# One layer with ternary weights on 8 cores: the scale of W_down summed in the first pass, and the down projection's weights loaded in pieces of half the width

## The diff under test

The sums over `W_down` move into the first pass, beside those over `W_up` and `W_gate`, with a third 1 MB buffer and the loads on ScalarE's queue; the `ps_r` matmuls are emitted ahead of that pass and their copy to `rbf` moves from ScalarE to VectorE. The steps in A block 0 go. In the B parts `wdn` is loaded for two column tiles at a time (256 columns, 512 KB) where it was four (512 columns, 1 MB), still in two buffers.

```diff
+    W("tensor", ("ufm", ut_v), ("wbq", v_wb), ("vv", v_gfe))
...
+    W("vector", ("tv", v_r))
+    v_rbf = OP("vector", "vv", lambda e: e.tensor_copy(out=rbf[:], in_=ps_r[0:64, :]))
+    wsl = [wstd[0], wstd[1], wstd2x]
     for k in range(EC):
...
+        for kind in range(2):
+            j = 2 * k + kind
+            b = j % 3
+            sl = wsl[b]
+            if kind == 0:
+                W("gpsimd", wfree[b])
+                wq3[b] = DMA("gpsimd", sn, sl[:],
+                             wg_in[128 * (k // 4):128 * (k // 4 + 1),
+                                   2048 * (k % 4):2048 * (k % 4 + 1)])
...
+            else:
+                W("scalar", wfree[b])
+                wq3[b] = DMA("scalar", sn, sl[:], wd_in[128 * k:128 * (k + 1), :])
+                W("vector", (sn, wq3[b]))
+                dlast = OP("vector", "vv", lambda e, s_=sl, c=k: e.tensor_reduce(
+                    out=acc_d[:, c:c + 1], in_=s_[:], axis=AXX, op=ALU.add,
+                    apply_absolute_value=True))
+                wfree[b] = ("vv", dlast)
...
-    wdn = [FN(nc.sbuf_tensor(f"wdn{i}", [128, BEC * 512], BF16)) for i in range(2)]
+    wdn = [FN(nc.sbuf_tensor(f"wdn{i}", [128, BEC * 256], BF16)) for i in range(2)]
...
-            g4 = c // 4
+            g4 = c // 2
...
-            if c % 4 == 0:
+            if c % 2 == 0:
                 W("sync", scr2_q[b][0], scr2_q[b][1], dn_free[db])
                 dnq[db] = DMA("sync", f"wd{db}",
-                              wdn[db][:].rearrange("p (k j) -> p k j", j=512),
-                              scr2_d[1024 * b:1024 * (b + 1), 512 * g4:512 * (g4 + 1)]
+                              wdn[db][:].rearrange("p (k j) -> p k j", j=256),
+                              scr2_d[1024 * b:1024 * (b + 1), 256 * g4:256 * (g4 + 1)]
                               .rearrange("(k p) j -> p k j", p=128))
...
-            if c % 4 == 3:
+            if c % 2 == 1:
                 dn_free[db] = ("tv", v_mmd)
...
-        if b == 0:
-            for i_ in range(EC):
-                steps.append(lambda i=i_: emit_one_down_scale(i))
...
-            h_rdy_d_v[0] = emit_fin(2, ("vv", dsc["last"]), acc_d, "gpsimd")
+            h_rdy_d_v[0] = emit_fin(2, ("vv", dlast), acc_d, "gpsimd")
```

More of the change, by code:

```diff
@@ L58, in build_core @@
                 + [f"{p}{i}" for p in ("ldd", "lgg", "lgd", "tdw", "dt",
-                                       "trU", "trG", "qd", "qw", "s2g") for i in range(2)]
+                                       "trU", "trG", "qd", "qw", "s2g") for i in range(3)]
                 + [f"{p}{i}" for p in ("ld", "tw") for i in range(3)]
@@ L103, in build_core @@
     wstd = [EN(nc.sbuf_tensor(f"wstd{i}", [128, 2048], F32)) for i in range(2)]
+    wstd2x = EN(nc.sbuf_tensor("wstd2x", [128, 2048], F32))
     terd_t = [EN(nc.sbuf_tensor(f"terd_t{i}", [128, 2048], BF16)) for i in range(2)]
@@ L263, in emit_fin @@
         return (fsem, w4)
[L265 to L299, removed]
     psm = ExitStack()
@@ L316, in build_core @@
                 OPq("tensor", fn)
-    W("scalar", ("tv", v_r))
-    v_rbf = OP("scalar", "av", lambda e: e.copy(out=rbf[:], in_=ps_r[0:64, :]))
+    W("vector", ("tv", v_r))
+    v_rbf = OP("vector", "vv", lambda e: e.tensor_copy(out=rbf[:], in_=ps_r[0:64, :]))
+    vfree = [("vv", 0), ("vv", 0), ("vv", 0)]
+    vq = [0, 0, 0]
+    wfree = [("vv", 0), ("vv", 0), ("vv", 0)]
+    wq3 = [0, 0, 0]
+    wsl = [wstd[0], wstd[1], wstd2x]
+    rlast = 0
+    glast = 0
+    dlast = 0
+    for k in range(EC):
+        for half in range(2):
+            ec = 2 * k + half
+            b = ec % 3
+            W("sync", vfree[b])
+            vq[b] = DMA("sync", f"ld{b}", wst[b][:],
+                        wu_in[128 * (ec // 8):128 * (ec // 8 + 1),
+                              1024 * (ec % 8):1024 * (ec % 8 + 1)])
+            W("vector", (f"ld{b}", vq[b]))
+            rlast = OP("vector", "vv", lambda e, bb=b, c=ec: e.tensor_reduce(
+                out=acc_u[:, c:c + 1], in_=wst[bb][:], axis=AXX, op=ALU.add,
+                apply_absolute_value=True))
+            vfree[b] = ("vv", rlast)
+        for kind in range(2):
+            j = 2 * k + kind
+            b = j % 3
+            sl = wsl[b]
+            sn = (f"lgg{b}" if kind == 0 else f"lgd{b}")
+            if kind == 0:
[4 more added lines that the diff above has]
+                W("vector", (sn, wq3[b]))
+                glast = OP("vector", "vv", lambda e, s_=sl, c=k: e.tensor_reduce(
+                    out=acc_g[:, c:c + 1], in_=s_[:], axis=AXX, op=ALU.add,
+                    apply_absolute_value=True))
+                wfree[b] = ("vv", glast)
+            else:
+                W("scalar", wfree[b])
+                wq3[b] = DMA("scalar", sn, sl[:], wd_in[128 * k:128 * (k + 1), :])
+                W("vector", (sn, wq3[b]))
+                dlast = OP("vector", "vv", lambda e, s_=sl, c=k: e.tensor_reduce(
+                    out=acc_d[:, c:c + 1], in_=s_[:], axis=AXX, op=ALU.add,
+                    apply_absolute_value=True))
+                wfree[b] = ("vv", dlast)
@@ L320, in build_core @@
+    h_rdy_u = emit_fin(0, rlast, acc_u, "sync")
+    h_rdy_g = emit_fin(1, ("vv", glast), acc_g, "sync")
+    z_tok = P1(nc.sbuf_tensor("z_tok", [128, TT * D], BF16))
+    z_tmp = P1(nc.sbuf_tensor("z_tmp", [128, 2 * T], F32))
+    s_stage = P1(nc.sbuf_tensor("s_stage", [128, 2 * D], BF16))
     v_ztok = 0
@@ L322, in build_core @@
     ztf = [("tv", 0), ("tv", 0)]
-    W("tensor", ("av", v_rbf))
+    W("tensor", ("vv", v_rbf))
     for c in range(DC):
@@ L418, in build_core @@
     u_free = [vfree[0], vfree[1], vfree[2]]
-    d_free = [gfree[0], gfree[1]]
+    d_free = [wfree[0], wfree[1]]
     dq = [0, 0]
-    dsc = {"last": 0}
     d_tq = [("qw0", 0), ("qw1", 0)]
@@ L452, in emit_one_ug_tile @@
                 ("vv", pair_last[0]), ("vv", pair_last[1]))
[L454 to L463, removed]
     def emit_one_down_tile(i, h_rdy_d):
@@ L569, in emit_B_block @@
                 for k in range(BEC):
-                    fn = lambda e, p_=pd, kk=k, h=hh, d_=db, j_=c % 4, hb=b % 2: e.matmul(
+                    fn = lambda e, p_=pd, kk=k, h=hh, d_=db, j_=c % 2, hb=b % 2: e.matmul(
                         p_[:, 512 * h:512 * (h + 1)],
-                        wdn[d_][:, 512 * kk + 128 * j_:512 * kk + 128 * (j_ + 1)],
+                        wdn[d_][:, 256 * kk + 128 * j_:256 * kk + 128 * (j_ + 1)],
                         hid[hb][:, T * kk + 512 * h:T * kk + 512 * (h + 1)],
```

## What the kernel has to compute

```python
def ternary_quant(w):
    scale = jnp.mean(jnp.abs(w)) + EPS
    q = jnp.clip(jnp.round(w / scale), -1.0, 1.0) * scale
    return w + jax.lax.stop_gradient(q - w)
wu, wg, wd = ternary_quant(W_up), ternary_quant(W_gate), ternary_quant(W_down)
up = jnp.einsum('bsd,ed->bse', x, wu)          # D = 2048, E = 8192
gate = jnp.einsum('bsd,ed->bse', x, wg)
hidden = jax.nn.silu(up) * gate
return jnp.einsum('bse,de->bsd', hidden, wd)
# x = layernorm(x + mix(x)); x = layernorm(x + ffn(x))
```

## Baseline

| What | Value |
|---|---|
| Time, median of 2 runs | 3392.57 us (3386.21 to 3398.92) |
| The profiled execution, slowest core | 3392.91 us, span 3391.4 us |
| Busy: PE (matmul), DVE (VectorE), ACT, POOL | 46%, 46%, 2%, 4% of the span |
| Moved by DMA | 505.58 MB, 149 GB/s over the span |
| First and last `acc_u` sum on VectorE start at | 133.7 and 554.1 us |
| `ps_r` matmuls (`u_fm`, `wbq`) on PE, first and last start | 133.9 and 143.3 us |
| First and last `acc_d` sum on VectorE start at | 832.0 and 1110.6 us |
| First `hid` on VectorE | 830.8 us |

### One profiled run, no edit

One profiled execution on the slowest core, in us unless ns is written; L12 is line 12 of the kernel. 1 busy time (PEld: TensorE's weight loads), 2 busy tenths in 40 slices (PEclk: granted clock), 3 DMA queues, 4 the chain that ended last, 5 costly groups with the idle time before them and its releaser, 6 DMA issues.

```text
span 3391.4 us, 18909 instructions; the slowest of 8 cores (3356.2 to 3391.4 us)
## 1 busy us (share of the span) xinstructions
PE 1556.9 (46%) x6530; PEld 672.4 (20%) x6530; DVE 1553.1 (46%) x1315; ACT 76.5 (2%) x70; POOL 139.0 (4%) x265
## 2 busy tenths in 40 slices
PE   0500000503630010165865867677577486968861
PEld 0100000201210000022322323223233132423430
DVE  1466664545555233473273274265255336063134
ACT  0000000000000000000000000000000000000000
POOL 0000000000111000000000000000000000000000
PEclk9855555556875555587988988889799699989995
DMA  6699995086667343453153153244334325042002
GB/s 204 167 315 312 315 316 166 0 192 172 238 228 247 111 149 137 160 192 112 61 182 136 56 177 134 86 137 151 110 116 151 118 75 174 1 158 84 0 25 99
DMA packets 167657, 505.58 MB, mean 149 GB/s; under 512 B 48570, under 2 KB 81484, under 8 KB 140876
## 3 DMA queue, kind: packets, MB, share of 16 engines
q1 hardware_dynamic: 91260, 244.05, 22.3%
q0 software_dynamic: 39056, 235.16, 20.2%
q10 hardware_dynamic: 37248, 25.17, 3.4%
HBM read 445.87 MB, written 50.33 MB: 146 GB/s over the span
## 4 chain that ended last, share of the span: by engine, by line
DMA 36%; PE 27%; DVE 23%; issue 11%; POOL 1%; DVEq 1%; SPq 0%; ACTq 0%; POOLq 0%; ACT 0%
DMA wstd<-w_down 17%; DMA wst<-w_up 11%; PE ps_a L505 9%; PE ps_a L517 9%; PE ps_a L570 7%; DVE terd_t L475 4%; DMA wdn<-scr_d_scr 3%; DVE terd_t L471 2%; DVE wgT L445 2%; DVE acc_d L459 2%; DVE wupT L441 2%; DVE wgT L441 2%; DMA ucst<-u 2%; DVE acc_u L280 1%; DMA wst<-w_gate 1%
## 5 line engine op out<-in xcount | busy, mean ns | idle before, releaser
L570 PE MATMUL ps_a<-hid,wdn 128*128 128x512 bf16 x2048 | 532.0, 420 | 728.7 <-DVE terd_t L475 255.2
L505 PE MATMUL ps_a<-s_fm,wupT 128*128 128x512 bf16 x2048 | 481.4, 396 | 436.0 <-DVE hid L536 272.3
L517 PE MATMUL ps_a<-s_fm,wgT 128*128 128x512 bf16 x2048 | 452.5, 379 | 0.0
L570 PEld LDWEIGHTS ps_a<-hid,wdn 128*128 128x128 bf16 x2048 | 208.3, 106 | 1048.4 <-issue 875.7
L505 PEld LDWEIGHTS ps_a<-s_fm,wupT 128*128 128x128 bf16 x2048 | 205.7, 101 | 704.8 <-issue 485.2
L536 DVE SCALAR_TENSOR_TENSOR hid<-ps_a,hc,sil 128x1024 bf16<-128x1024 f32 x64 | 81.6, 1281 | 558.2 <-PE ps_a L517 558.2
L471 DVE TENSOR_SCALAR terd_t<-wstd,hc 128x2048 bf16<-128x2048 f32 x64 | 82.2, 1285 | 465.4 <-DMA wstd<-w_down 465.4
L517 PEld LDWEIGHTS ps_a<-s_fm,wgT 128*128 128x128 bf16 x2048 | 200.4, 98 | 241.6
L343 PE MATMUL ps_t<-ident_s,z_tmp 128*128 128x128 f32 x128 | 31.0, 424 | 471.9 <-DVE z_tmp L335 471.9
L280 DVE TENSOR_REDUCE acc_u<-wst 128x1 f32<-128x1024 f32 x128 | 155.2, 1214 | 133.4 <-DMA wst<-w_up 133.4
L459 DVE TENSOR_REDUCE acc_d<-wstd 128x1 f32<-128x2048 f32 x64 | 146.2, 2286 | 126.3 <-DMA wstd<-w_down 126.3
(11 more groups left out here) (69 smaller groups left out, 344.5 us busy)
## 6 DMA issues: line engine op xcount, KB each, us to landing
wst<-w_up SPq DMA_DIRECT2D x256, 512.0 KB, 6.3
wstd<-w_down POOLq DMA_DIRECT2D x128, 1024.0 KB, 6.4
wstd<-w_gate POOLq DMA_DIRECT2D x64, 1024.0 KB, 8.9
wst<-w_gate SPq DMA_DIRECT2D x128, 512.0 KB, 4.2
scr_d_scr<-terd_t POOLq DMA_DIRECT2D x64, 512.0 KB, 3.0
wdn<-scr_d_scr SPq DMA_DIRECT2D x32, 1024.0 KB, 6.8
ucst<-u ACTq DMA_DIRECT2D x8, 1024.0 KB, 6.2
out<-ost SPq DMA_DIRECT2D x8, 1024.0 KB, 3.9
```

The lines of the kernel that those rows point to most:

```text
L505: fn = lambda e, p_=pa, cc=c, h=hh, s_=s, ci_=ci: e.matmul(p_[:, 512 * h:512 * (h + 1)], wupT[:, 8192 * (s_ % 2) + SUPE * cc + 128 * ci_: ...
L517: fn = lambda e, p_=pg, cc=c, h=hh, s_=s, ci_=ci: e.matmul(p_[:, 512 * h:512 * (h + 1)], wgT[:, 8192 * (s_ % 2) + SUPE * cc + 128 * ci_: 8 ...
L570: fn = lambda e, p_=pd, kk=k, h=hh, d_=db, j_=c % 4, hb=b % 2: e.matmul(p_[:, 512 * h:512 * (h + 1)], wdn[d_][:, 512 * kk + 128 * j_:512 * ...
```

## On the chip

The kernel now needs 3.2% more time.

| | Before | After |
|---|---|---|
| Median | 3404.74 us (10 runs) | 3502.31 us (11 runs) |
| Ratio, 95% interval | | 1.0324 (1.0281 to 1.0367) |
| Span of the profiled execution, slowest core (core 7 in both) | 3391.4 us | 3486.5 us |

In some executions of both kernels part of the chip ran at a lower clock and the time was up to 115 us longer; the ratio leaves them out. The change made the kernel slower by 3.2%.

The account below looks back on a forecast made before the run. The prediction took the first pass to be bound by DMA and the B parts by VectorE. It summed 3393 + 37 (moved sums) + 105 (stalls behind wdn loads) to about 3535 us, range 3440 to 3610.

Parts of the forecast that it names:

- more late loads: B parts: three VectorE stalls a block become seven, +15 us a block, +105 us in the seven blocks quantizing a next one.
- The size of one stall: B parts: VectorE idles about 6.5 us per late wdn load before, 4.9 us after, with half the bytes landing in 5.2 us.
- The moved sums: First pass through A block 0: 212 + 10 - 176 - 9 = +37 us for moving the sums over W_down.
- the rate of the first pass: First pass: bound by DMA at 317 GB/s, so another 67.1 MB cost 212 us.
- a later start: First pass: VectorE must also await the ps_r matmuls, about 10 us more.
- The gain in A block 0: A block 0: without its interleaved sums the scale can be spread once its matmuls are done, 176 us off.
- The 9 us from fewer early loads in the stage ahead: Stage preceding A block 0: two early 1 MB loads of W_down leave it, about 9 us off.
- The way to no slowdown: First pass at 340 GB/s (+169 us), small loads landing under 3.5 us: about 3390 us; within 2% given 0.18.

## Looking back

### Why the prediction was right, and which terms were off

The forecast was 3535 us, in a range of 3440 to 3610, slower by over 2%; 3502.31 us were measured, ratio 1.0324. The direction and the mechanism were right.

- **Main cause: more late loads.** In the B parts SP issues each load of quantized `W_down` (`wdn`) just before PE needs it, and VectorE, which adds PE's results, then stands idle. I said that halving these loads turns three such stalls in each block into seven, 21 into 49 in the seven blocks that quantize a next one, for +105 us. The traces show 21 stalls behind these loads before and 49 after, 130.2 and 230.6 us, so +100.4 us: 28 more at 4.7 us, less 1.5 us on each of the 21 that were there. The stretch grew by 92.9 us in the profiled execution. With the narrow loads alone put into the kernel before, it became 2.7% slower (ratio 1.0266); with the wide loads put back into the changed kernel, it came to 1.0032; with the narrow loads kept in the changed kernel but each issued one load earlier, it fell to 0.9726. So the price is a load that is issued late, paid once per load. My rows from before showed only VectorE's idle time; that SP's late issue sets it is shown by the run with the earlier issue.
- **The size of one stall was nearly right, and a smaller term was missing.** I put 6.5 us for a stall before and 4.9 for one after, from a load of half the bytes landing in 5.2 us; the load did land in 5.2 us (median), and the stalls were 6.2 and 4.7. Part of each is PE at the low clock: in one stall of the changed kernel 16 matmuls took 6.32 us at a granted clock of 0.57 after a wait of 4.35 us, and 3.61 us at 1.00 otherwise. Over the whole stretch PE's matmuls took 43.8 us longer for the same number, so by this estimate about half of what the stalls grew by is the clock and not the landing. I had not counted seven short waits of the kernel before, 15.1 us together, behind no load; the changed kernel has one, of 1.5 us, so that VectorE's idle time ahead of its additions grew by 86.7 us (145.4 to 232.1).
- **The moved sums were mis-sized: +37 us forecast, +0.8 us found in the profiled execution at B block 0's first addition, where the moved work is over.** The step that was off is the rate of the first pass: I kept the 317 GB/s of the kernel before and got +212 us, plus 10 for a later start. The pass took 608.7 us for 201.3 MB, 331 GB/s, and started 8.7 us later, so that it ended 193.7 us later, where I had 222. I had read a DMA share of 0.94 as full. With two 1 MB buffers in place of three and all else equal the pass took 647.4 us where it took 622.5 on the same chip, and on all eight cores it was longer, so it was the third buffer that raised the rate, as far as one execution of each tells; a third queue with two buffers left it at 311 GB/s. Another 5.8 us, in the stage from the sums over `W_down` to that first addition, I had not forecast.
- **The gain in A block 0 was right:** 176 us forecast, 184 found (from 298.3 to 113.9 us); its matmuls then ran at a granted clock of 0.98, 112 us busy where they had been 120. The 298.3 us less PE's 119.6 are 178.7 and not the 176 that I took off, a slip that changes little. The 9 us from fewer early loads in the stage ahead were only 2.9.
- **Where the expected gain of the move went.** Taking the sums out of A block 0 saves 184 us there, since its PE had idled for over half of it; but the bytes do not vanish, and the first pass, where DMA was at a share of 0.97, ended 194 us later for reading them. With the loads kept wide, the move cost 0.3% (interval 0.1 to 0.6%), about 11 us.
- **The way to no slowdown that I named** needed 340 GB/s in the pass, by three queues and deeper buffers, and stalls that in sum cost no more than before, by loads that land in under 3.5 us. The first half came true in part (331 GB/s); the second did not, since the loads landed in 5.2 us.

### What to carry to other kernels

Before a load is split into smaller ones, look at when it is issued: if it leaves just before its user needs it, every piece pays a latency that the bytes hardly shorten, here 5.2 us for half of what took 6.8. Issuing the same pieces one load ahead moved this kernel from 3.2% slower to 2.7% faster, with the same two buffers: in a list that runs in order, a second buffer alone did not fetch ahead, because the load stood behind another load's wait. The Trainium skill gives the rule ("DMA: Bandwidth & Descriptors", section "Rules for kernel authors") to issue a DMA early and to wait for it late. The two ratios, 1.0324 and 0.9726, bear it out. And before work is moved out of a stage that idles, look at what is scarce in the stage that takes it; here the bytes went into a pass with a DMA share of 0.97, and the 184 us that A block 0 gained were paid back there.

### What the runs showed that was not expected

- A DMA share of 0.94 was not the end: with a third 1 MB buffer the share went to 0.97 and the pass from 317 to 331 GB/s (from 311 to 323 between two kernels on one chip), while a third queue by itself did nothing (311 against 310).
- A load of half the size saved only 1.6 of 6.8 us.
- PE can make VectorE wait with no load behind it: after a pause of 3.45 us its next 16 matmuls took 6.55 us at a granted clock of 0.54, and VectorE waited 2.8 us. This is block 1 of the kernel before, which had one wait behind no load in each block.
- Taking away 200 us of VectorE's idle time (232.1 to 32.2) by issuing the loads earlier shortened its stretch by 176.5 us (1876.6 on the slowest core of the one profile, 1700.1 on that of the other): 13 us came back as waits for `W_up` and `W_gate`, whose requests now stand behind a wait for PE (2.5 to 15.6 us), and 12 us in waits for `W_down` in the same stretch (277.0 to 289.2 us).
